# A GRU step whose r and z sums get PSUM banks of their own, r first

## What was changed

r and z sums go to banks of their own (`r_bank`, and `z_bank`, which was `rope_bank`), by matmuls of 128 columns, 64 in place of 32. Their order is: low weights of the first two chunks for r, then for z; high weights of those chunks for r; low weights of the last two chunks for r; high weights of the first two for z; high weights of the last two for r, which completes r; then the rest of z. VectorE waits for r before its first transposes and for z before the third. The rope projection and the latents of kv, which had `rope_bank`, move into `q_bank` beside q, with waits that keep the users of that bank apart; gate inputs and the folding of value weights move to `turn_bank` and `y_bank`. The dummy matmuls wait for two transposes of the step before in place of four. The first tile's latent work is spread over one more step.

```diff
@@ -50,10 +50,10 @@
 
 
 
-FIRST_UNIT = {P: 13, HALF_P: 12}
-LATENT = {P: dict(q=(1, 2, 3), kv=(4, 5), keep_q=3, keep_kv=5, squares=(4, 6), keys=7, sums=(7, 7), mean=8, diagonal=9,
-                  spread=11, scale=11, parts=12, rows=13),
-          HALF_P: dict(q=(1, 1, 2), kv=(2, 3), keep_q=2, keep_kv=3, squares=(3, 4), keys=5, sums=(7, 7), mean=7,
+FIRST_UNIT = {P: 14, HALF_P: 12}
+LATENT = {P: dict(q=(1, 2, 3), kv=(5, 6), keep_q=3, keep_kv=6, squares=(4, 7), keys=8, sums=(8, 8), mean=9, diagonal=10,
+                  spread=12, scale=12, parts=13, rows=14),
+          HALF_P: dict(q=(1, 1, 2), kv=(2, 3), keep_q=3, keep_kv=3, squares=(4, 4), keys=5, sums=(7, 7), mean=7,
...
-    rz_bank, n_bank, y_bank, q_bank, s_bank, turn_bank, rope_bank, o_bank = bank
+    r_bank, n_bank, y_bank, q_bank, s_bank, turn_bank, z_bank, o_bank = bank
 
     def q_out(g):
 
-        return rz_bank if g > FIRST[-1] and (g - FIRST[-1]) % 2 else q_bank
+        return r_bank if g > FIRST[-1] and (g - FIRST[-1]) % 2 else q_bank
+
+    def rope_out_of(q):
+
+        return z_bank[:, 0:P] if q == len(TILES) - 1 else q_bank[:, P:2 * P]
+
+    def latent_q_out(q, m):
+
...
@@ -523,24 +546,29 @@
             def step(t):
 
 
-                for c in range(C):
-                    if c == 0:
-                        pe.wait_ge(h_done, max(4 * t - 1, 1))
-                    elif c == C // 2:
-                        pe.wait_ge(h_done, max(4 * t + 1, 2))
-                    for j in range(4):
-                        pe.matmul(rz_bank[32 * j:32 * j + 2, 0:2 * P], h_parts[:, c, 6:8],
-                                  w_low[:, c, j * 2 * P:j * 2 * P + 2 * P], start=(c == 0), stop=False,
-                                  skip_group_check=True)
-
-                for c in range(C):
-                    if c % (C // 2) == 0:
-                        pe.wait_ge(h_low, 2 * t + 1 + c // (C // 2))
-                    for j in range(4):
-                        mm = pe.matmul(rz_bank[32 * j:32 * j + 2, 0:2 * P], h_parts[:, c, 4:6],
-                                       w_high[:, c, j * 2 * P:j * 2 * P + 2 * P], start=False, stop=(c == C - 1),
-                                       skip_group_check=True)
-                mm.then_inc(rz_mm, 1)
+                def part(gate, low, half):
+
+                    w, cells = (w_low, slice(6, 8)) if low else (w_high, slice(4, 6))
+                    for c in range(C)[HALF_CHUNKS[half]]:
+                        for j in range(4):
+                            cols = slice((2 * j + gate) * P, (2 * j + gate) * P + P)
+                            mm = pe.matmul((r_bank, z_bank)[gate][32 * j:32 * j + 2, 0:P], h_parts[:, c, cells],
+                                           w[:, c, cols], start=(low and c == 0), stop=(not low and c == C - 1),
+                                           skip_group_check=True)
+                    return mm
+
+                pe.wait_ge(h_done, max(4 * t - 1, 1))
+                part(0, True, 0)
+                part(1, True, 0)
+                pe.wait_ge(h_low, 2 * t + 1)
+                part(0, False, 0)
...
@@ -571,9 +599,11 @@
                         pe.wait_ge(q_low, FIRST[q] - SPLIT_UNIT)
                     else:
                         pe.wait_ge(q_copied, FIRST[q])
+                    if q > 0:
+                        pe.wait_ge(rot_done, FIRST[q])
                 for c in range(C):
                     for n, (w, part) in enumerate(PRODUCTS):
-                        mm = pe.matmul(q_bank[:, m * P:m * P + width], w_qa[:, w, c, m * P:m * P + P],
...
@@ -647,10 +677,12 @@
                 else:
 
                     pe.wait_ge(rot_done, g)
+                    if q < len(TILES) - 1:
+                        pe.wait_ge(*((q_low, g - SPLIT_UNIT) if q == SPLIT else (q_copied, g)))
                 for i in range(max(len(heads) // 2, 1)):
                     for m in range(QC):
                         for n, (w, part) in enumerate(PRODUCTS):
-                            mm = pe.matmul(rope_bank[:, i * width:i * width + width],
+                            mm = pe.matmul(rope_out_of(q)[:, i * width:i * width + width],
                                            w_rope[:, heads[0] // 2 + i, w, m * P:m * P + P], q_parts[:, part, m, 0:width],
                                            start=(m == 0 and n == 0), stop=(m == QC - 1 and n == 2))
                 mm.then_inc(rope_mm, 1)
@@ -665,6 +697,8 @@
                     pe.wait_ge(q_low, g - SPLIT_UNIT)
                 elif g > FIRST[q]:
                     pe.wait_ge(q_copied, g)
+                if FIRST[q] < g < FIRST[-1]:
+                    pe.wait_ge(rot_done, g)
                 for i, head in enumerate(heads):
                     for m in range(QC):
                         for n, (w, part) in enumerate(PRODUCTS):
@@ -856,15 +890,15 @@
                 between(t)
                 if t not in busy:
                     if t > 0:
-                        pe.wait_ge(turned, 4 * t)
-                    stay_warm(rz_bank[0:1, 2 * P:4 * P], w_high[:, 0, 0:2 * P], WARM)
+                        pe.wait_ge(turned, 4 * t - 2)
+                    stay_warm(r_bank[0:1, 2 * P:4 * P], w_high[:, 0, 0:2 * P], WARM)
                 step(t)
 
             last = len(TILES) - 1
 
             def warm(count):
 
-                stay_warm(rz_bank[0:1, 0:2 * P], wqk[:, 0, 0, 0:2 * P], count)
+                stay_warm(r_bank[0:1, 0:2 * P], wqk[:, 0, 0, 0:2 * P], count)
 
             pe.wait_ge(turned, 4 * T)
             for m in range(QC):
...
@@ -1183,7 +1217,7 @@
                 def turn_gate(i, half):
 
                     dve.transpose(turn[:, i, HALF_CHUNKS[half], 1:33],
-                                  rz_bank[:, i * P + half * HALF_P:i * P + half * HALF_P + HALF_P]).then_inc(turned, 1)
+                                  (r_bank, z_bank)[i][:, half * HALF_P:half * HALF_P + HALF_P]).then_inc(turned, 1)
 
                 def gate(i, half, signal):
 
@@ -1214,11 +1248,12 @@
                                            h_cells[:, H_CELLS * half:H_CELLS * half + FULL_CELLS], 0.0, ALU.mult,
                                            ALU.add).then_inc(h_done, 1)
 
-                dve.wait_ge(rz_mm, t + 1)
+                dve.wait_ge(r_mm, t + 1)
                 dve.wait_ge(rz_put, t + 1)
                 turn_gate(0, 0)
                 turn_gate(0, 1)
                 gate(0, 0, r_pre)
+                dve.wait_ge(z_mm, t + 1)
                 turn_gate(1, 0)
                 gate(0, 1, r_pre)
                 turn_gate(1, 1)
...
@@ -1294,13 +1329,15 @@
                 q, heads = UNITS[g]
                 start, width = TILES[q]
                 dve.wait_ge(rope_mm, ropes_until(g))
+                if q < len(TILES) - 1:
+                    dve.wait_ge(q_copied, g + 1)
                 if g >= 2:
                     dve.wait_ge(s_mm, g - 1)
                 for i, head in enumerate(heads):
                     rows = slice(head % 2 * DR, head % 2 * DR + DR)
                     for j in range(2):
                         mul = dve.tensor_tensor(q_rot[j * DR:j * DR + DR, g % 2, i * width:i * width + width],
-                                                rope_bank[rows, i // 2 * width:i // 2 * width + width],
+                                                rope_out_of(q)[rows, i // 2 * width:i // 2 * width + width],
                                                 rope_q[rows, j, start:start + width], ALU.mult)
                 mul.then_inc(rot_done, 1)
 
```

More of the change, by code:

```diff
@@ L242, in recurrence_and_attention, with latent_kv_out, keys_out @@
     row_inv = sb("row_inv", [P, 2])
-    rz_bank, n_bank, y_bank, q_bank, s_bank, turn_bank, rope_bank, o_bank = bank
+    r_bank, n_bank, y_bank, q_bank, s_bank, turn_bank, z_bank, o_bank = bank
     def q_out(g):
-        return rz_bank if g > FIRST[-1] and (g - FIRST[-1]) % 2 else q_bank
+        return r_bank if g > FIRST[-1] and (g - FIRST[-1]) % 2 else q_bank
+    def rope_out_of(q):
+        return z_bank[:, 0:P] if q == len(TILES) - 1 else q_bank[:, P:2 * P]
+    def latent_q_out(q, m):
+        width = TILES[q][1]
+        return q_bank[:, m * width:m * width + width]
+    def latent_kv_out(q, i):
+        width = TILES[q][1]
+        if q == len(TILES) - 1:
+            return z_bank[:, i * P:i * P + width]
+        start = (i + QC) % (QC + 1) * P if width == P else (QC + i) * width
+        return q_bank[:, start:start + width]
+    def keys_out(q):
+        width = TILES[q][1]
+        if q == len(TILES) - 1:
+            return z_bank[:, 2 * P:2 * P + width]
+        start = P if width == P else (QC + 2) * width
+        return q_bank[:, start:start + width]
     def o_out(g):
@@ L297, in recurrence_and_attention @@
     keys_high, keys_low, q_low, probs_low = sem("keys_high"), sem("keys_low"), sem("q_low"), sem("probs_low")
-    rz_mm = sem("rz_mm")
+    r_mm, z_mm = sem("r_mm"), sem("z_mm")
     turned = sem("turned")
@@ L491, in gate_input @@
```

(62 more changed lines are left out.)

## What the kernel has to compute

```python
def cell(h, x):
    gi = x @ W_ih + b_ih
    gh = h @ W_hh + b_hh
    i_r, i_z, i_n = jnp.split(gi, 3, axis=-1)
    h_r, h_z, h_n = jnp.split(gh, 3, axis=-1)
    r = jax.nn.sigmoid(i_r + h_r)
    z = jax.nn.sigmoid(i_z + h_z)
    n = jnp.tanh(i_n + r * h_n)
    h_new = (1.0 - z) * n + z * h
    return (h_new, h_new)
...
q = (_rmsnorm(x @ w_q_a, q_a_ln) @ w_q_b).reshape(b, s, H, DQ)
q_nope, q_pe = (q[..., :DN], q[..., DN:])
...
q_pe = _apply_rope(q_pe, cos, sin)
```

## Baseline

| what | value |
| --- | --- |
| time, median of 3 (lowest to highest) | 1512.6 us (1508.6 to 1517.2) |
| the profiled execution's own span, slowest core (all eight) | 1502.3 us (1496.3 to 1502.3) |
| PE busy | 1452.8 us, 97% |
| PEld busy (weight loads) | 1110.5 us, 74% |
| DVE busy | 1188.7 us, 79% |
| ACT busy | 892.0 us, 59% |
| mean granted TensorE clock, per core | 0.989 to 0.993 |
| idle of DVE before the transposes L1185, for the sums | 151.4 us, 293 times |
| TensorE or its weight load at L532 waiting for the state's scans L1206 and L1212 | 307, 40 and 44 times |
| idle of the first weight load of the n products (L549), released by nothing seen | 91.7 us, 406 times |

### One profiled run, no edit

The page is one execution under the profiler, slowest core; times in us unless marked ns, Lnnn a source line. Parts: engine busy times, 40 slices in busy tenths (PEclk is TensorE's granted clock), DMA queues, the critical chain, the costliest instruction groups (busy, mean ns, idle before and its releaser), DMA issues. The chain is left out here.

```text
span 1502.3 us, 94763 instructions; the slowest of 8 cores (1496.3 to 1502.3 us)
## 1 busy us (share of the span) xinstructions
PE 1452.8 (97%) x38621; PEld 1110.5 (74%) x38621; DVE 1188.7 (79%) x9175; ACT 892.0 (59%) x5752; POOL 33.6 (2%) x63
## 2 busy tenths in 40 slices
PE   5999999999999999999999999999999999999998
PEld 5777776777788877777777777777777777777777
DVE  3777778888888888888888888888888877887743
ACT  4677777766566555665555655555555565665322
POOL 0010110000000000000000000000000000000000
PEclk9999999999999999999999999999999999999989
DMA  6333334431100001011001010110100000001300
GB/s 183 81 86 95 109 97 126 129 98 34 31 4 4 4 15 36 25 36 36 25 25 36 26 36 26 36 36 25 36 25 25 22 4 4 4 4 41 133 2 15
DMA packets 34326, 68.19 MB, mean 45 GB/s; under 512 B 5216, under 2 KB 17760, under 8 KB 33504
## 3 DMA queue, kind: packets, MB, share of 16 engines
q1 hardware_dynamic: 30048, 49.53, 11.3%
q0 software_dynamic: 3840, 12.59, 2.7%
HBM read 55.29 MB, written 6.82 MB: 41 GB/s over the span
## 5 line engine op out<-in xcount | busy, mean ns | idle before, releaser
L1185 DVE STREAM_TRANSPOSE turn<-bank 128x64 f32<-128x64 f32 x2048 | 409.1, 233 | 157.8 <-PE bank L540 151.4
L549 PEld LDWEIGHTS pair<-h_parts,late 128*128 128x128 f16 x8192 | 433.0, 95 | 118.8 <-issue 91.7
L928 ACT ACTIVATE n_coef<-pre 128x2 f32<-128x2 f32 x1024 | 207.4, 207 | 460.9 <-DVE pre L1191 460.9
L549 PE MATMUL pair<-h_parts,late 128*128 128x2 f16 x8192 | 478.2, 165 | 2.0 <-ACT pair L956 2.0
L552 PE MATMUL pair<-h_parts,late 128*128 128x4 f16 x8192 | 471.7, 165 | 0.0
L552 PEld LDWEIGHTS pair<-h_parts,late 128*128 128x128 f16 x8192 | 438.3, 96 | 0.0
L532 PE MATMUL bank<-late,h_parts 128*2 128x256 f16 x8192 | 317.2, 272 | 16.3 <-DVE h_parts L1206 8.4
L540 PE MATMUL bank<-late,h_parts 128*2 128x256 f16 x8192 | 316.0, 273 | 0.1
L1191 DVE TENSOR_REDUCE pre<-turn 128x2 f32<-128x6 f32 x2048 | 268.5, 131 | 1.5
L532 PEld LDWEIGHTS bank<-late,h_parts 128*2 128x2 f16 x8192 | 128.5, 81 | 162.1 <-DVE h_parts L1206 91.9
L1206 DVE TENSOR_TENSOR_SCAN h_parts<-h_coef,pair 128x16 f16<-128x16 f32 x1024 | 191.4, 187 | 47.2 <-issue 2.2
(11 more groups left out here) (225 smaller groups left out, 1520.6 us busy)
## 6 DMA issues: line engine op xcount, KB each, us to landing
raw<-in_ffn POOLq DMA_DIRECT2D x48, 256.0 KB, 3.2
raw<-in_ffn SPq DMA_DIRECT2D x48, 256.0 KB, 3.3
late<-tern_scratch SPq DMA_DIRECT2D x3, 2048.0 KB, 16.7
fold_in<-in_fold SPq DMA_DIRECT2D x16, 320.0 KB, 3.0
fold_in<-in_fold SPq DMA_DIRECT2D x16, 256.0 KB, 2.8
wqk_mem<-in_w_hh SPq DMA_DIRECT2D x4, 768.0 KB, 12.8
tern_scratch<-abs_out SPq DMA_DIRECT2D x24, 128.0 KB, 1.8
tern_scratch<-tern_piece SPq DMA_DIRECT2D x24, 128.0 KB, 1.8
```

Source lines behind the costliest of these rows:

```text
L549: pe.matmul(terms[:, 1:5:2], w_low[:, c, RZ + m * P:RZ + m * P + P], h_parts[:, c, 6:7].to_broadcast([P, 2]), start=(m % 2 == 0 and c == 0 ...
L928: act.activation(n_coef[:, chunks, 3], pre[:, 0, chunks], ACT.Tanh, scale=0.5 / UP).then_inc((r_and_s, s_rest)[half], 1)
L1185: dve.transpose(turn[:, i, HALF_CHUNKS[half], 1:33], rz_bank[:, i * P + half * HALF_P:i * P + half * HALF_P + HALF_P]).then_inc(turned, 1)
```

## Timing with the edit

The edit cost 18.5% of the run time.

The changed kernel takes 1789.7 us (median of 4, 1787.9 to 1796.2) against 1512.5 us: ratio 1.185, 95% interval 1.181 to 1.189. That is 277 us more, 0.54 us for each of the 512 steps. The profiled execution spans 1787.4 us on its slowest core.

What follows compares the result with a forecast made beforehand. The prediction took one recurrence step, about 2.52 us, 512 times, as the bound. The loop through the n products gains 0.055 us in some 390 steps, 21 us: 1512.6 + 21 = 1534 us, range 1496 to 1580.

Steps and rivals of the forecast that it cites:

- TensorE's work stays 16 x 0.053 = 0.85 us: In the r and z sums, a round of 128 columns takes half of 0.107 us, so only the order of work changes.
- The other tail is an issue limit for narrow matmuls, far slower.: Slow-side case for the 128-column r/z matmuls: a limit on issuing them makes the kernel far slower; no chance of its own given.
- The wait for the low part inside the sums, 0.12 us: In the r/z sums, the first high product waits for the low part's subtraction; TensorE stands about 0.12 us, sums end 0.11 later.
- The earlier r is won on a path that no longer ends last.: r's sum comes 0.12 us earlier, but the later n products and second n scan rule the loop: +0.055 us.
- TensorE waits for the state in some 390 of 512 steps.: Steps of the recurrence, by the profile's table, in which the loop's +0.055 us counts: 390 x 0.055 = 21 us.
- In the others its own work rules and is unchanged.: In the steps where TensorE does not wait for the state, its own work sets the time, so the change adds nothing.

## Looking back

### Why the prediction was wrong

The forecast was 1534 us, 1496 to 1580; 1789.7 us were measured. It priced TensorE's work by array time (the columns that pass through the array), and took an equal array time for an equal cost.

- **The step that failed: "TensorE's work stays 16 x 0.053 = 0.85 us".** It does in the array, and a step that has its instructions runs its 64 products as fast as that. But each matmul brings a weight load, so 32 more matmuls are 64 more instructions a step, from 146 to 210 in the trace. TensorE's instructions come in blocks of 256. At the step of 2.635 us that core 5 had before, 210 a step would need a block every 3.21 us; before it was one every 4.62 us. The trace of the changed kernel shows that where TensorE waits for a block, it starts on it 3.75 us after the one before in the median, 3.44 us in the shortest twentieth, and 3.86 us in the mean over all blocks, which at 210 instructions a step is its mean step of 3.165 us. At 235 block boundaries TensorE begins nothing for over 0.35 us, 177 us in all on core 5, and the kernel before has no such stand on that core. This is the main cause: with every r/z matmul cut in two and nothing else changed, the kernel of before took 1749.3 us, 239 us more, of the 277.

  The Trainium skill ("Runtime: NRT & Kernel Launch", Instruction fetch mechanics) says that an engine's instructions stream in by blocks of 256 which its sequencer fetches ahead, and that the fetch is hidden because instructions are dispatched more slowly than they arrive. By the blocks of 256, the trace agrees (431 for 110,002 instructions). By the hiding it does not: in this kernel TensorE bursts at 7 ns an instruction and then stands until the next block.

- **"The other tail is an issue limit for narrow matmuls, far slower."** The tail was seen, but as a price of the single matmul, and it got next to no weight; the runs show a limit on each 256 instructions instead. The four matmuls seen to start together within 20 ns, from which it was argued that there is room, came in a burst after a wait for the state, with their instructions at hand. The profile of before shows the blocks of 256, but not the limit: its shortest intervals (one in twenty under 3.72 us) could as well be stretches of quick work. It could have warned, as the change would ask for 3.21 us, an interval that no block of before had.

- **The wait for the low part inside the sums, 0.12 us.** The size was about right. With 256-column matmuls in that kind of order, the gap at that place is 0.09 us longer than its neighbours in the mean (0.185 against 0.097 us) and the sums' matmuls take 1.15 in place of 1.05 us in the median step. In the changed kernel itself, in the 206 steps of core 5 without such a stand and at full clock, that gap is 0.08 us longer than its neighbour in the mean. The kernel with 256-column matmuls, with most other parts of the change in it, takes 1547.1 us, so the small loss that was forecast has about the right size there. It was a side cost here.

- **"The earlier r is won on a path that no longer ends last."** Not decided. In a step with its instructions at hand, the transposes of r began 0.89 us after the first product (1.10 before), yet the second n scan came after 1.99 us (2.01 before), and the next subtraction 1.53 us after the sums' end; with the 0.21 us to the first high product, twelve rounds of 0.056 and 0.17 us of passage that is a loop of 2.58 us, near the 2.57 us forecast and above the 2.52 us of before. It is worked out, not run. The 206 steps named above took 2.73 us in the mean, against 2.71 for such steps of the kernel with all matmuls cut in the old order and 2.63 before: no gain from the order is seen, but shorter waits for blocks may lie in both.

- **"TensorE waits for the state in some 390 of 512 steps."** The 390 add waits of the matmuls to waits of the weight loads of the same steps; in the trace of before they fall in 341 steps. The sum would have been 1531 us in place of 1534, so this changes nothing.

- **TensorE's clock**, for which the forecast had no term. The changed kernel's cores show 0.924 to 0.946; core 5 ran 271 us at 1.2 GHz, 24 us before. The 84 steps that touch such a stretch took 3.75 us in the mean, the other 427 took 3.05. If all of that difference were the clock's it would be 59 us of the 277; since a starved step is slower at either level, it is an upper bound. What brought it on is not shown: the busy share of TensorE had fallen from 97% to 89%, but with z's low-weight products left out of the change it was 95%, and core 5 ran 396 us at 1.2 GHz.

- **"In the others its own work rules and is unchanged."** Wrong for the same reason: steps with attention work between them hold the most instructions (246 at the 95th percentile, 201 in the median step), and all steps draw on the same blocks.

### What to carry to other kernels

Count TensorE's instructions, two for each matmul, beside its columns: divide the span by the blocks of the instruction queue, and ask what interval the change will need. Cutting a matmul in two costs hardly any array time (64 matmuls of 128 columns took 1.06 us, 32 of 256 columns 1.05 us), but a block of 256 instructions cannot be done faster than the next one comes. Here that took 3.75 us in the median and hardly ever less than 3.44: cutting half of the products asked for a block every 3.79 us and cost 25 us, cutting all asked for 3.21 us and cost 239. A burst rate seen after a wait says what the array can do, not what it can be fed.

### What the runs showed that was not expected

- TensorE's instruction blocks: where TensorE waits for them, one per 3.75 us in the median and 3.44 us in the shortest twentieth, 13.4 to 14.6 ns for each instruction, though a transfer takes 1.1 us. Before the transfer lie 1.2 us from TensorE's start on the block before, behind it 1.4 us until TensorE starts again. What fills these two times no run here shows.
- "Issue" as a releaser, with stretches up to 3.4 us, is how a missing block looks in the waits; up to 0.4 us it also stands before the n products of kernels that lack nothing. The long ones end mostly 1.3 to 1.55 us after the block's own record ends.
- Matmuls of 2 stationary columns in the four column groups start 3 to 4 ns apart, then a round waits for the columns: 13 to 14 ns a matmul at 128 columns. The n products, whose stationary operand is all 128 columns, go 25 ns apart in every kernel, at 2 or 4 moving columns. The Trainium skill ("TensorE: Matmul & The Clock Gate", Measured speedup vs the span model) gives about 4 ns for each further tile of a pack; the trace agrees.
- Two kernels of equal instruction count differed by 67 us (1535.9 us for the kernel of before with the low half of its products cut, 1603.4 us for the change without z's low-weight products), with 29 and 396 us at 1.2 GHz on core 5. Outside those stretches their steps are alike, 2.67 and 2.65 us.
